# A pipelined decoder layer on one core: the attention step recut from five stages to seven, with TensorE's 128x128 work gathered in two blocks

**Trace summary.** How to read it: one execution, slowest core, us unless ns; L and a number is a source line. 1 busy time by engine, 2 the same in 40 slices (tenths; PEclk the granted TensorE clock), 3 DMA queues, 4 the chain that set the end, 5 groups by cost and what they waited for, 6 DMA issues and landing times.

```text
span 729.6 us, 28111 instructions
## 1 busy us (share of the span) xinstructions
PE 578.4 (79%) x11476; PEld 396.9 (54%) x11477; DVE 412.6 (57%) x1113; ACT 276.0 (38%) x498; POOL 183.4 (25%) x273
## 2 busy tenths in 40 slices
PE   3589999999999999999999988899463007766770
PEld 2256666666656666666656655566453006555660
DVE  5246556565556666666655555554547706655562
ACT  0032333323334444444445544545411005444440
POOL 4311111111111111111111111110265843444440
PEclk9999999999999999999999999999765559887785
DMA  9411110111112222221111111110000011111118
GB/s 307 183 54 38 43 52 25 51 37 39 52 46 71 62 73 67 65 68 55 53 50 49 47 51 51 51 51 18 1 29 21 31 47 45 50 50 47 43 32 237
DMA packets 58348, 44.53 MB, mean 61 GB/s; under 512 B 6720, under 2 KB 55744, under 8 KB 58032
## 3 DMA queue, kind: packets, MB, share of 16 engines
q1 hardware_dynamic: 55728, 34.79, 16.4%
q0 software_dynamic: 2272, 4.67, 1.9%
q10 hardware_dynamic: 288, 4.19, 1.4%
HBM read 14.77 MB, written 16.28 MB: 43 GB/s over the span
## 4 chain that ended last, share of the span: by engine, by line
PE 66%; issue 9%; POOL 8%; ACT 6%; DVE 5%; DMA 4%; SPq 2%; ACTq 0%; POOLq 0%; DVEq 0%
PE psum L851 15%; PE psum L923 8%; PE psum L901 7%; PE psum L915 6%; POOL slots L400 6%; PE psum L858 4%; PE psum L935 4%; PE psum L962 3%; PE psum L1099 2%; PE psum L972 2%; PE psum L950 2%; DMA apart<-qkT 2%; PE psum L1000 2%; ACT vb L445 2%; PE psum L897 1%
## 5 line engine op out<-in xcount | busy, mean ns | idle before, releaser
L579 DVE TENSOR_REDUCE mrow<-psum 128x16 bf16<-128x1024 f32 x96 | 117.6, 1225 | 115.7 <-PE psum L851 115.0
L851 PE MATMUL psum<-apart,qkT 32*64 32x256 f32 x3072 | 135.3, 403 | 16.1 <-DMA apart<-qkT 11.7
L435 ACT ACTIVATE probT<-psum 128x1024 f32<-128x1024 f32 x96 | 98.3, 1024 | 101.4 <-PE psum L901 100.5
L851 PEld LDWEIGHTS psum<-apart,qkT 32*64 32x64 f32 x3072 | 47.1, 131 | 62.6 <-issue 39.7
L369 POOL TENSOR_TENSOR veps<-mom,eps 128x2 f32<-128x2 f32 x48 | 9.3, 194 | 251.1 <-DVE mom L600 251.1
L469 ACT ACTIVATE hT<-psum 128x256 f32<-128x256 f32 x48 | 18.4, 383 | 133.4 <-PE psum L972 133.4
L901 PE MATMUL psum<-own,mrow 64*64 64x64 bf16 x3072 | 66.4, 194 | 0.0
L923 PE MATMUL psum<-xT,wqkv 128*128 128x256 f32 x160 | 50.2, 430 | 15.1 <-ACT xT L490 12.7
L915 PE MATMUL psum<-probT,vb 128*18 128x64 f32 x3072 | 61.9, 221 | 0.0
L1073 PE MATMUL psum<-consts,xs 128*128 128x128 f32 x39 | 13.1, 336 | 59.7 <-DMA xs<-slots 35.5
L382 POOL TENSOR_TENSOR x<-x,rows 128x256 f32 (+1 forms) x32 | 24.3, 758 | 144.0 <-DVE xn L635 141.6
(11 more groups left out here) (141 smaller groups left out, 1080.4 us busy)
## 6 DMA issues: line engine op xcount, KB each, us to landing
apart<-qkT SPq DMA_DIRECT2D x192, 64.0 KB, 1.9
slots<-zero SPq DMA_DIRECT2D x48, 193.5 KB, 2.9
w<-in_w ACTq DMA_DIRECT2D x2, 2048.0 KB, 13.2
xs<-slots SPq DMA_DIRECT2D x39, 64.5 KB
ctx_in<-in_ctx SPq DMA_DIRECT2D x16, 128.0 KB, 2.8
y<-results SPq DMA_DIRECT2D x4, 512.0 KB, 6.1
out_x<-y SPq DMA_DIRECT2D x4, 512.0 KB, 5.0
results<-ys,result_row POOLq DMA_INDIRECT x39
```

The costliest lines, as they stand in the source:

```text
L435: nc.scalar.activation(probT[:, t, :], kq_ps, ACT.Exp, scale=SCALE).then_inc(a_exp, 1)
L579: nc.vector.tensor_reduce(mrow[:, t, :], qk_ps.rearrange("p (h s) -> p h s", h=HEADS), AX.X, ALU.max).then_inc(d_max, 1)
L851: last = mm(ps[64 * b:64 * b + 64, bank * 512 + later * 256:bank * 512 + later * 256 + 256], qkT[of, par, which, tok(t, b)], apart[of, par ...
```

**Starting point.**

| what | value |
|---|---|
| median of 3 runs | 731.89 us (731.58 to 733.41) |
| the profiled execution's own time | 731.43 us |
| its span in the profile | 729.6 us |
| PE busy | 578.4 us (79% of the span) |
| PE weight load busy | 396.9 us (54%) |
| DVE busy | 412.6 us (57%) |
| ACT busy | 276.0 us (38%) |
| POOL busy | 183.4 us (25%) |
| mean granted TensorE clock | 0.91 |

**Reference program.**

```python
x = x + attn(_layernorm(x), qkv_w, proj_w, proj_b, slopes)     # layer 0
x = x + xattn(_layernorm(x), ctx, ctx, Wq, bq, ...)            # layer 1
x = x + ffn(_layernorm(x), ln1_w, ..., w1, w2)                 # layer 2 and the experts

# layer 0
q, k, v = (x @ qkv_w.T).reshape(B, N, 3, H, D) ...
q = q * cos + _rotate_half(q) * sin       # the same for k
w = softmax(q k^T * SCALE + alibi)
out = (w v) @ proj_w.T + proj_b
# layer 1: q from x, k and v from ctx, with biases; softmax(q k^T / sqrt(8)) v, Wo, bo
# layer 2
x = x + _msa(_layernorm(x, ln1_w, ln1_b), w_qkv, w_proj)
x = x + _moe_mlp(_layernorm(x, ln2_w, ln2_b), gate_w, gate_b, w1, w2)
# _moe_mlp: expert = argmax(x @ gate_w + gate_b); gelu(x w1[expert]) w2[expert]
```

**Patch.** The step has seven stages, N, G, F, C, V, B, O: layernorm (N), its transpose and the projections (G), rotation of q and k and the copy into `apart` (F), scores and values as before (C, V), transposes of the result (B), and output projection and residual (O). Each layer peels 8 steps ahead of its loop, where it was 6, and after the last layer 6 steps drain where it was 4. On TensorE the full-size matmuls of a step stand in two blocks, one after each half of the step, and the ALiBi matmuls open each group of scores with `start=True` where they stood between the halves; the product with the values now stands between the halves. The 2-column matmul on zeros that opened each subtraction of the maxima is gone. The rotated q and k come from a partition shuffle on VectorE of the projected q and k, in place of two matmuls with `wrot`. The context is laid out transposed in DRAM, so that it is loaded as `ctxT` with no transposes on TensorE and no copy by ScalarE. The parts of routing are spread over the six draining steps.

```diff
         def pipeline(eng, step, drained):
 
             for layer in range(LAYERS + 1):
-                for u in range(6 if layer < LAYERS else 4):
-                    step(*(unit(layer, u - k) for k in range(5)), u % 2)
+                for u in range(8 if layer < LAYERS else 6):
+                    step(*(unit(layer, u - k) for k in range(7)), u % 2)
                     if layer == LAYERS:
                         drained(u)
                 if layer < LAYERS:
-                    with eng.Fori(3, UNITS // 2) as i:
+                    with eng.Fori(4, UNITS // 2) as i:
                         for par in (0, 1):
-                            step(*(unit(layer, 2 * i + (par - k), 6 + par - k) for k in range(5)), par)
+                            step(*(unit(layer, 2 * i + (par - k), 8 + par - k) for k in range(7)), par)
 
...
-            cv = ins["ctx"].rearrange("(u t r) s d -> u (r s) t d", r=2, t=TPU)
+            cv = ins["ctx"].rearrange("p (u c) -> u p c", c=COLS)
             for u in (0, 1):
-                sp.dma_start(ctx_in[:, u, :, :], cv[u]).then_inc(ctx_sem[u], 16)
-
+                sp.dma_start(ctxT[:, u, :], cv[u]).then_inc(ctx_in[u], 16)
             cleared = slots.rearrange("(n t p) d -> n p t d", p=P, t=CLEAR)
             sp.wait_ge(setup_pool, 4)
 
-            def step(G, F, C, V, B, par):
-                if G is not None and G.layer == 1 and G.least > UNITS + 1:
-                    sp.wait_ge(ctx_used, G.n - UNITS - 1)
-                    sp.dma_start(ctx_in[:, par, :, :], cv[G.u]).then_inc(ctx_sem[par], 16)
+            def step(N, G, F, C, V, B, O, par):
                 if F is not None:
                     f = F.n
                     sp.wait_ge(a_qk if F.layer else d_qk, f + 1 - (UNITS if F.layer else 0))
                     for s in range(SLOTS):
-                        sp.dma_start(apart[s::SLOTS, 1 - par, :, s, :], qkT[s::SLOTS, 1 - par, :, :]).then_inc(apart_in[1 - par], 16)
-                if G is not None:
-                    sp.dma_start(cleared[G.n], zero[:, None, :].broadcast_to([P, CLEAR, DIM + 1])).then_inc(zeroed, 16)
+                        sp.dma_start(apart[s::SLOTS, par, :, s, :], qkT[s::SLOTS, par, :, :]).then_inc(apart_in[par], 16)
+                if N is not None and N.layer == 1 and N.least > UNITS + 1:
+                    sp.wait_ge(p_v, N.n - 1)
+                    sp.dma_start(ctxT[:, par, :], cv[N.u]).then_inc(ctx_in[par], 16)
+                if N is not None:
+                    sp.dma_start(cleared[N.n], zero[:, None, :].broadcast_to([P, CLEAR, DIM + 1])).then_inc(zeroed, 16)
 
...
-            def step(G, F, C, V, B, par):
-                fpar = 1 - par
-                if F is not None:
+            def step(N, G, F, C, V, B, O, par):
+                if F is not None and F.layer:
                     f = F.n
-                    if F.layer:
-                        act.wait_ge(p_qk, f + 1)
-                        act.wait_ge(p_s, 2 * f - 1)
-                        if F.layer == 1:
-                            for i in range(2):
-                                last = nc.scalar.activation(qkT[:, fpar, i, :], m1[:, i * COLS:(i + 1) * COLS],
-                                                            ACT.Identity, bias=cols[:, i:i + 1])
-                        else:
-                            last = nc.scalar.activation(qkT[:, fpar, :, :].rearrange("p a c -> p (a c)"), m1, ACT.Copy)
-                        last.then_inc(a_qk, 1)
+                    act.wait_ge(p_qk, f + 1)
+                    act.wait_ge(p_s, 2 * f - 1)
+                    if F.layer == 1:
+                        for i in range(2):
+                            last = nc.scalar.activation(qkT[:, par, i, :], m1[:, i * COLS:(i + 1) * COLS],
+                                                        ACT.Identity, bias=cols[:, i:i + 1])
+                    else:
+                        last = nc.scalar.activation(qkT[:, par, :, :].rearrange("p a c -> p (a c)"), m1, ACT.Copy)
+                    last.then_inc(a_qk, 1)
                 if V is not None:
                     exponentials(V, 1)
-                if B is not None:
-                    b_ = B.n
-                    act.wait_ge(p_t2, b_ + 1)
-                    if B.least:
-                        act.wait_ge(p_out, b_)
-                    nc.scalar.activation(hT[:, :], m2[:, 0:COLS], ACT.Copy).then_inc(a_hT, 1)
+                if G is not None:
+                    act.wait_ge(p_xT, G.n + 1)
+                    by_half = xT[:, :].rearrange("p (t b s) -> p b t s", t=TPU, b=2)
+                    by_tile = m1[:, 0:COLS].rearrange("p (b t s) -> p b t s", t=TPU, b=2)
+                    if G.layer == 2:
+                        nc.scalar.activation(by_half, by_tile, ACT.Identity, bias=cols[:, 3:4], scale=cols[:, 2:3]).then_inc(a_xT, 1)
+                    else:
+                        nc.scalar.activation(by_half, by_tile, ACT.Copy).then_inc(a_xT, 1)
+                if F is not None and F.layer != 1:
+                    values_apart(F, O, par)
                 if C is not None:
                     exponentials(C, 0)
                 if V is not None:
@@ -475,22 +474,12 @@
                     if V.least:
                         act.wait_ge(p_t1, v)
                     nc.scalar.activation(oT[:, :], pv_ps, ACT.Copy).then_inc(a_oT, 1)
-                if F is not None and F.layer != 1:
-                    values_apart(F, fpar)
-                if G is not None:
-                    n = G.n
-                    act.wait_ge(p_xT, n + 1)
-                    if G.least:
-                        act.wait_ge(p_v, n)
-                    by_half = lambda ap: ap.rearrange("p (t b s) -> p b t s", t=TPU, b=2)
-                    by_tile = lambda ap: ap.rearrange("p (b t s) -> p b t s", t=TPU, b=2)
-                    if G.layer == 1:
-                        nc.scalar.activation(by_half(cT[:, :]), by_tile(m1[:, COLS:2 * COLS]), ACT.Copy)
-                    if G.layer == 2:
-                        nc.scalar.activation(by_half(xT[:, :]), by_tile(m1[:, 0:COLS]), ACT.Identity, bias=cols[:, 3:4],
-                                             scale=cols[:, 2:3]).then_inc(a_xT, 1)
-                    else:
-                        nc.scalar.activation(by_half(xT[:, :]), by_tile(m1[:, 0:COLS]), ACT.Copy).then_inc(a_xT, 1)
+                if B is not None:
+                    b_ = B.n
+                    act.wait_ge(p_t2, b_ + 1)
+                    if B.least:
+                        act.wait_ge(p_out, b_)
+                    nc.scalar.activation(hT[:, :], m2[:, 0:COLS], ACT.Copy).then_inc(a_hT, 1)
 
...
-            nc.vector.memset(nothing[:, :], 0.0)
...
-            def step(G, F, C, V, B, par):
-                fpar = 1 - par
-                if G is not None:
-
-                    n = G.n
-                    if G.layer == 0:
-                        dve.wait_ge(x_in if G.least < 2 else x_rest_in, 16)
+            def step(N, G, F, C, V, B, O, par):
+                if F is not None and F.layer == 0:
+
+                    f = F.n
+                    dve.wait_ge(p_qk, f + 1)
+                    if F.least:
+                        dve.wait_ge(d_qk, f)
+                    tab = lambda name: const(name)[:, None, :].broadcast_to([P, 2 * COLS // SEQ, SEQ])
+                    blocks = lambda ap: ap.rearrange("p (b s) -> p b s", s=SEQ)
+                    nc.vector.tensor_tensor(blocks(rope_a[:, :]), blocks(m1), tab("cos"), ALU.mult).then_inc(d_rope, 1)
+                    nc.vector.stream_shuffle(rope_b[:, :], m1, [(p + 16) % 32 for p in range(32)]).then_inc(d_rope, 1)
+                    dve.wait_ge(d_rope, 3 * f + 2)
+                    nc.vector.tensor_tensor(blocks(rope_b[:, :]), blocks(rope_b[:, :]), tab("sin"), ALU.mult).then_inc(d_rope, 1)
+                if N is not None:
+
+                    n = N.n
+                    if N.layer == 0:
+                        dve.wait_ge(x_in if N.least < 2 else x_rest_in, 16)
                     else:
                         dve.wait_ge(d_res, n - UNITS + 1)
-                    if G.least:
+                    if N.least:
                         dve.wait_ge(g_veps, n)
-                        dve.wait_ge(p_xT, n)
                         nc.vector.memset(carrier[:, :], 0.0)
                     for t in range(TPU):
-                        nc.vector.bn_stats(stats[:, t, :], x[:, TPU * G.u + t, :]).then_inc(d_stats, 1)
+                        nc.vector.bn_stats(stats[:, t, :], x[:, TPU * N.u + t, :]).then_inc(d_stats, 1)
                     dve.wait_ge(d_stats, 2 * n + 2)
                     nc.vector.memset(carrier[:, :], 0.0)
                     for t in range(TPU):
                         nc.vector.bn_aggr(mom[:, t, :], stats[:, t, :]).then_inc(d_mom, 1)
+                if F is not None and F.layer == 0:
+
+                    dve.wait_ge(d_rope, 3 * f + 3)
+                    if F.least > 1:
```

(213 more changed lines are left out.)

73 lines of the change are left out of this document (34 added, 39 removed).

**Predicted.** TensorE was taken to bound the attention pipeline. Gains of 26, 12 and 21 us in layers 0, 1 and 2 made 59 us; with 6 us given back, 731.9 - 59 + 6 = 679 us, range 663 to 700.

**After the run.** The edit saved 10.2% of the run time.

The kernel after takes 657.86 us (median of 4 runs, 656.2 to 660.91) beside 732.62 us for the kernel before in the same measurement. The ratio is 0.8985, 95% interval [0.8949, 0.9021]: 74.8 us less. The time lies under the range of 663 to 700 us.

The account below looks back on a forecast made before the run.

Parts of the forecast that it names:

- TensorE bounds the pipeline: Attention pipeline: TensorE is busy 119.5 of 120 us in layer 0, so what leaves it should leave the time.
- VectorE's room: Attention pipeline: VectorE, at 7.1 us per unit, has room for the shuffle's added work.
- Two more stages would cost about 6 us and the routing would stay as it was: Pipeline ends: one more light step at start and end, about 3 us each; routing and experts nearly unchanged.
- The turns between forms of work: TensorE order: about four turns fewer in layer 0, two in the others, at 0.1 us each: 0.4 and 0.2 us.
- Layer 0, 1.6 us a unit forecast: Layer 0: rotated projection 0.96 us, zero matmuls 0.26 and turns 0.4 go; 1.6 us x 16 = 26 us.
- The price given for VectorE's shuffle: VectorE: the shuffle adds some 0.7 us per unit, estimated from neighbours of the same size.
- Layer 1, 0.75 us forecast: Layer 1: context transposes about 0.3 us, zero matmuls 0.26 and turns 0.2 go; 0.75 x 16 = 12 us.
- Layer 2, 1.3 us forecast: Layer 2: wait for xT 0.84 us, zero matmuls 0.26 and turns 0.2 go; 1.3 x 16 = 21 us.
- The wait of layer 2's projections for xT: Layer 2: 8.4 us waited in ten units should go, with half a step between transpose and use.
- The strongest way to slower: Layer 0: shuffle of 4 us or more delays first row maxima, longer drain delays routing; about 740 us; slower chance 0.03.

**Why the prediction had the direction and the bound right and the size too small.**

The kernel went from 731.89 us (732.62 us measured again beside the new one) to 657.86 us; 679 us was forecast, with a range from 663 to 700 us. Two steps of the forecast failed: it took the tail behind the pipeline to get longer where it got shorter, and it counted too few changes between forms of work on TensorE.

Three words are used below. The slot of a group of matmuls is the time from its start to the start of the next group. An island is a group of full-size matmuls (128*128) between smaller ones (the scores, the subtraction of the maxima, the product with the values). A turn is a change from full-size to smaller work or back, so that an island has two.

**The main cause of the measured gain is the recut order; the removed matmuls come second.** Three differences between measured kernels show it:

| step | time | worth |
|---|---|---|
| the kernel before | 731.9 us | |
| the rotated projection, the zero matmuls and the context transposes removed, old stages and order | 715.9 us | 16 us |
| the new seven stages and two blocks, with the routing at its old places | 669.1 us | 47 us |
| the routing spread over the draining steps (the kernel after) | 657.9 us | 11 us |

The split depends on the sequence. The slots of the removed matmuls add up to some 32 us (1.21, 0.52 and 0.25 us a unit in the three layers), and only 16 us of them arrived in the old order. So up to 16 of the 47 us may be removed time that only the new order lets through. No kernel with the new order and the removed matmuls kept was measured, nor one with seven stages and the old order of forms.

**The sum, in the forecast's own parts.** From the first row maxima to the last, the pipeline took 475.3 us before (31.0 to 506.3 us) and 408.8 us after (32.1 to 440.9 us): 66.5 us less, where 59 us were forecast. At both ends together 6 us more were forecast, and the start took 1.1 us more and the tail 10.3 us less.

**TensorE bounds the pipeline: right.** In layer 0 it was busy for 119.5 of 120 us before and for 78.9 of 80 us after, at full granted clock both times. VectorE's room was put at 7.1 us of work a unit; its 71.1 us in 120 us are 6.7 us for a step of 11.35 us, a misreading without consequence.

**Two more stages would cost about 6 us and the routing would stay as it was: wrong, and the largest step of the miss in the net time.** Each of the two light steps was put at 3 us. The start cost 1.1 us (first row maxima at 32.1 and not 31.0 us), and two more draining steps cost 0.7 us: with the routing at its old places, the last scatter starts 88.3 us behind the last row maxima, where it was 87.6 us in the kernel before. The routing parts were spread over four draining steps where they had stood in the last three, and the prediction priced nothing for that. With them back in their old places the kernel took 669.1 us, 11.2 us more: GpSimd started its first scatter 3.9 us later and stood 6.67 us waiting for the second group's slots. Without this gain the time would have lain in the forecast range.

**The turns between forms of work: counted too few, at a price that came out right by luck.** The prediction took 0.1 us for a turn, from the 0.13 us slot of a two-column matmul on zeros, and counted four fewer turns in layer 0 and two fewer in the others. That slot is no turn: with the zero matmuls alone removed it vanished, 0.24 us a step in layers 0 and 2, and the matmul behind did not pay for it. The count was short. In layers 1 and 2 full-size work stood in five islands a step and now stands in two blocks; in layer 0 it stood in four islands of f32 work and two of f16 ALiBi matmuls, and now in two blocks. Moving one f32 island back between the halves of the scores, with the same matmuls, lengthened the step by 0.20, 0.20 and 0.19 us in the three layers and the kernel by 6.3 us. That is 0.1 us for each of its two turns, so the price was right though its source was not. Three islands fewer are thus about 0.6 us a unit where 0.2 was put down. The slots in one step of each kernel agree (us, read from the timelines of TensorE):

| full-size group | layer 0 before | layer 0 after | layer 2 before | layer 2 after |
|---|---|---|---|---|
| 4 transposes of the product with the values | 0.71 | 0.50 | 0.71 | 0.50 |
| output projection | 0.54 | 0.44 | 0.54 | 0.44 |
| 2 transposes of the layernorm | 0.22 | 0.50 | 0.28 | 0.35 |
| 2 transposes of the result | 0.36 | 0.27 | 0.37 | 0.27 |
| projection of q and k | 0.97 | 0.87 | 1.06 | 0.87 |
| projection of the values | 0.55 | 0.44 | 0.64 | 0.54 |
| sum | 3.35 | 3.02 | 3.60 | 2.97 |

The two projections in layer 2, before and then after:

```profile
420.33 0.71 PE L935 MATMUL psum<-wqkv,xT 128*128 128x128 f32 x4
420.97 0.69 PE L851 MATMUL psum<-apart,qkT 32*64 32x256 f32 x16
...
425.70 1.13 PE L923 MATMUL psum<-xT,wqkv 128*128 128x256 f32 x4 [0.93 <-ACT xT L490]
426.76 0.69 PE L851 MATMUL psum<-apart,qkT 32*64 32x256 f32 x16
```

```profile
379.06 1.03 PE L962 MATMUL psum<-xT,wqkv 128*128 128x256 f32 x4
379.93 0.61 PE L970 MATMUL psum<-wqkv,xT 128*128 128x128 f32 x4
380.47 0.69 PE L842 MATMUL psum<-apart,qkT 32*64 32x256 f32 x16
```

The Trainium skill, page TensorEngine Tiling (Array Packing), section Key Properties, says that a change of the tiling mode drains TensorE. By that rule an island in another form costs time whatever it computes; the 0.2 us of the moved transposes agrees. The f16 ALiBi matmuls put back between the halves cost only about 0.1 us an island, so the form alone does not set the price. Whether the difference is the loading of f32 weights was not tried. One reading hints at it: behind full-size work the first weight load of the projections starts 0.10 us ahead of their first matmul (126.69 and 126.79 us in the kernel after), and behind smaller work both start at 123.30 us in the kernel before.

**Layer 0, 1.6 us a unit forecast: 1.55 us measured (steps of 11.35 to 9.80 us), in part because two errors cancel.** By the slots, 0.96 + 0.25 us were removed and 0.61 us came from fewer islands (the table's rows without the layernorm), where 0.4 was forecast; but the two transposes of the layernorm grew by 0.28 us, a wait for VectorE told below that the forecast's sum had left out. The prediction also took a removed slot for removed time, which holds only in the new order. With the rotated projection and the zero matmuls gone but the old order kept, the slots shrank by 0.96 + 0.25 us and the step by only 0.79 us. TensorE came to wait for the DMA that copies q and k apart (3.9 us in eleven waits), which starts after VectorE's rotation. There the addition that ends the rotation started 4.8 us ahead of the scores that use it (123.94 and 128.74 us); it was 6.3 us in the kernel before (126.15 and 132.45 us). In the new order the projections come a stage earlier, the addition starts 7.8 us ahead (121.24 and 129.06 us), and this wait is rare (2.5 us in five waits over the whole pipeline). The price given for VectorE's shuffle, 0.7 us, was right: it takes 0.73 us for 128x512.

```profile
128.48 0.73 DVE L580 STREAM_SHUFFLE rope_b<-psum 128x512 f32<-128x512 f32 x1
```

The Trainium skill, page VectorE: DVE Perf Modes, section The perf-mode tier table, lists the shuffle and float32 `tensor_tensor` both in the mode of one element a cycle. This case's trace agrees: 0.73 us for the shuffle beside 0.69 us for the multiplication next to it, of the same size.

**Layer 1, 0.75 us forecast: 1.02 us measured (9.01 to 7.99).** The slot of the context transposes was 0.27 us, as forecast, and the zero matmuls and three islands add 0.24 and 0.6 us: 1.1 us. Some is given back, as the transposes of the layernorm have a slot of 0.51 us where it is 0.35 in layer 2: the scores behind them start at 264.33 us, and ScalarE's exponentials end at 264.18 us. While the old order stood, only half of the zero matmuls' time arrived in this layer (0.12 of 0.24 us a step), since TensorE then waited 0.22 us for the exponentials.

**Layer 2, 1.3 us forecast: 1.83 us measured (9.65 to 7.82).** It adds up: 0.93 us of wait for ScalarE's xT (0.84 forecast), 0.24 us of zero matmuls (measured alone), 0.6 us of islands (0.2 forecast), 1.77 of the measured 1.83 us.

**The wait of layer 2's projections for xT, the transposed layernorm that ScalarE copies, would go: right, and shown to be a matter of order.** It was 12.7 us in fifteen waits. With only those projections moved behind the scores in the old kernel it was gone, for a gain of 9.7 us in all. Some was given back there, as two halves of scores with nothing between them took 1.44 us and not 1.24. The new order keeps the product with the values between them.

**The strongest way to slower, VectorE delaying the row maxima in layer 0: it exists, at a fraction of the feared size, and not by the shuffle.** The addition that ends the rotation waits for the scores and then runs ahead of the maxima, so TensorE's next block starts when the maxima end (VectorE, then TensorE with its weight load, PEld):

```profile
121.24 0.69 DVE L604 TENSOR_TENSOR qkT<-rope_a,rope_b 128x512 f32<-128x512 f32 x1 [0.34 <-PE psum L842]
121.85 1.22 DVE L567 TENSOR_REDUCE mrow<-psum 128x16 bf16<-128x1024 f32 x1
```

```profile
122.62 0.38 PE L943 MATMUL psum<-consts,xn 128*128 128x128 f32 x2
123.12 0.11 PEld L849 LDWEIGHTS psum<-alibi_qk,pick 128*128 128x128 f16 x2 [0.35 <-DVE mrow L567]
```

The maxima end at 123.07 us and TensorE goes on at 123.12. The two transposes ahead have a slot of 0.50 us here, of 0.35 us in layer 2, and of 0.22 us inside a block of the kernel before: by these slots some 0.16 to 0.28 us a unit is still to be had, an estimate that no run tried.

**What to carry to other kernels.**

Where one engine is full, its time is the sum of the slots from start to start, and a removed instruction gives its slot only if what it waits for next is ready: ask of each removal which wait it uncovers, and shift stages so that there is slack between the product and its use. On TensorE count the islands of full-size f32 work among packed small matmuls and merge them (0.2 us each here), but keep something between two groups that wait for each other. Read what a diff does to the drain of a pipeline as carefully as to its loop: spreading the work of the tail over the draining steps was worth 11 of 75 us.

**What the runs showed of the hardware that was not expected.**

- A full-size island between smaller matmuls costs TensorE 0.2 us with two f32 transposes and about 0.1 us with four f16 matmuls of 512 columns, at the same 128*128 form and full granted clock.
- A matmul of two columns has a slot of 0.12 us of its own, which vanishes with it: 96 of them were worth 7.9 us, where 96 x 0.12 is 11.5 us, in part because in layer 1 half of it became a wait for the exponentials.
- A second group of sixteen scores that waits for the first to be finished, with nothing between them, adds 0.2 us (1.44 us for both, 2 x 0.62 otherwise).
